# Four stages behind the front of an audio tower put into one section, with the stages' ends and starts interleaved

### What does this kernel compute?

```python
h = layernorm(patches(x) @ W.T + b) * gamma + beta            # tokeniser
low = causal_conv(h) + conv_b; hid = LN(low + sqrt_beta**2*(h-low) + h)
q, k, v = heads(hid)                                           # 8 heads of 8
s = q @ k.T / sqrt(8); p_ = softmax(masked s); dist = sqrt(clip((total - cumsum(p_)) * |i-j|, 0))
p = softmax(s * clip(exp(-softplus(gamma) * dist), 1e-5, 1e5)); p[first row] = 0
h = h + (p @ v) @ out_w.T + out_b                              # attention
x = LN(h)
w = softmax((x @ W_x) @ W_slice / temp)                        # 8 heads, 64 slices
st = (w.T @ (x @ W_fx)) / (w.sum(rows) + 1e-5)
h = h + (w @ softmax(st Wq (st Wk).T / 8) @ (st Wv)) @ W_out   # FFN
h = h + window_attention(LN(h))                                # windows of 64
t = LN(h); c = top-2 of softmax(t @ router.T), normalised
h = h + t + sum_e c[e] * (gelu(t @ w1[e]) @ w2[e] + b2[e])     # experts (MoE)
```

### What was edited?

The four stages become functions that give back their engines' steps, and one block calls them for each engine in a written order. The last batches of a stage and the first of the next stand between each other. The moments' roots are taken in two groups of batches for each layer norm. The FFN's weights are folded in the first batches of attention, into tiles that lie in columns of `W` which the front used, or beside it. Five tiles of the FFN and four of the window stage get their zeros by DMA from rows of `W` that hold zeros; `kq`, `vo` and `kq_fx` lie in attention's `PT`. The inverse sums of attention lie in `oT`. The banks of PSUM of the last two stages are numbered anew. The 32 fill matmuls ahead of the last two stages go. The result is stored in two parts, of twelve batches and of four.

```diff
-        def layer_stats(tag, eps, on_the_way=False):
+        def measure(st, batches):
+            rows = range(batches.start * TT, batches.stop * TT)
+            for row in rows:
+                last = nc.vector.bn_stats(parts_of_rows[:, row, :], h_all[:, row, :])
+            st.link(last)
+            for row in rows:
+                last = nc.vector.bn_aggr(moments[:, row, :], parts_of_rows[:, row, :])
+            st.link(last)
+        def variances(dve, batches, kept=0):
+            if kept:
+                dve.wait_ge(kept_moments, kept)
+            nc.vector.tensor_scalar(rows_of(var, batches), moments[:, batches.start * TT:batches.stop * TT, 1],
+                                    1e-5, None, ALU.add).then_inc(has_var, 1)
+        def row_roots(act, n, batches):
+            act.wait_ge(has_var, n + 1)
+            nc.scalar.activation(rows_of(std, batches), rows_of(var, batches), ACT.Ln).then_inc(has_std, 1)
+            act.wait_ge(has_std, 2 * n + 1)
+            nc.scalar.activation(rows_of(std, batches), rows_of(std, batches), ACT.Exp, scale=-0.5).then_inc(has_std, 1)
...
+                def fold_small():
+                    t_.matmul(psum[0:D, BANK_KQ, 0:D], w("fk_w"), w("fq_w"), start=True, stop=True)
+                    t_.matmul(psum[0:D, BANK_VO, :], w("fv_w"), w("fout_w"), start=True, stop=True).then_inc(fw_tensor, 1)
...
+            def sync(sp, done):        # of the FFN; the window stage has one like it, with six transfers
+                zeros = w("x_w", P)[D:P, 0:2 * ROWS]
+                sp.wait_ge(done.sem, done.done(B - 1))
+                for tile in (xT[D:P], VO[D:P], stT[D:P], mixT[D:P], aT[D:P]):
...
+                    for at in range(0, flat.shape[1], 2 * ROWS):
+                        sp.dma_start(flat[:, at:at + 2 * ROWS], zeros).then_inc(zeroed, 16)
...
-                    fill(X_BANK, 16)
-                    pe.wait_ge(ready, 3)
-                    pipeline(pe, step, 3, 2)
+                return step
...
+            @block.tensor
+            def _(pe):
+                fold_small()
+                alone(attn, -2, -1)
+                scores(0, 0, range(2, len(BANKS)))
+                fold_wide()
+                scores(1, 1, range(0, 2))
+                scores(1, 1, range(2, len(BANKS)))
+                fold_mix()
+                scores(2, 0, range(0, 2))
+                alone(attn, 1, 2)
+                turns(pe, attn, 2, B - 2)
+                alone(attn, B - 2, B + 1)
+                pe.wait_ge(ffn_ready, 1)
+                alone(ffn, -2, -1)
+                pe.wait_ge(attn_copied.sem, attn_copied.done(B - 1, 1))
+                alone(ffn, -1, 0)
+                last_values(B - 1, 1)
+                projection(B - 1, 1)
+                alone(ffn, 0, 1)
+                pe.wait_ge(attn_added.sem, attn_added.done(B - 1))
+                alone(ffn, 1, 2)
+                turns(pe, ffn, 2, B - 2)
+                alone(ffn, B - 2, B)
+                pe.wait_ge(win_ready, 4)
+                alone(win, -3, -1)
+                ffn_scores(B - 1, 1)
+                alone(win, -1, 0)
+                ffn_transposed(B - 1, 1)
+                ffn_attended(B - 1, 1)
+                ffn_rows(B - 1, 1)
+                alone(win, 0, 1)
+                pe.wait_ge(ffn_at["h_added"].sem, ffn_at["h_added"].done(B - 1))
+                alone(win, 1, 2)
+                turns(pe, win, 2, B - 4)
+                alone(win, B - 4, B)
+                pe.wait_ge(moe_ready, 1)
+                alone(moe, -3, -1)
+                alone(win, B, B + 1)
+                alone(moe, -1, 0)
+                alone(win, B + 1, B + 2)
+                alone(moe, 0, 2)
...
+            @block.scalar
+            def _(act):
...
+                row_roots(act, 4, EARLY3)
+                alone(win, B - 1, B)
+                moe_x(0, 0)
+                alone(win, B, B + 1)
+                moe_tanh(0, 0)
+                moe_x(1, 1)
+                moe_tanh(1, 1)
+                alone(win, B + 1, B + 2)
+                row_roots(act, 5, LATE3)
+                a.preload_act_table_set("gelu_and_others")
+                alone(moe, 0, 2)
...
+            @block.gpsimd
+            def _(pool):
+                attn_gpsimd(pool)
...
+                pool.wait_ge(ffn_ready, 1)
+                alone(ffn, -2, 0)
+                win_prepare(attn_added)
+                moe_prepare()
+                alone(ffn, 0, 2)
...
+            @block.vector
+            def _(dve):
+                keep_small()
+                masked(0, 0)
+                running_sums(0, 0)
+                distances(0, 0)
+                masked(1, 1)
+                keep_wide()
+                running_sums(1, 1)
+                distances(1, 1)
+                scaled(0, 0)
+                keep_mix()
...
+                turns(dve, attn, 2, B - 2)
+                alone(attn, B - 2, B - 1)
+                scaled(B - 2, 0)
+                shifted(B - 2, 0)
+                measure(st, range(0, 7))
+                heads_outputs(B - 3, 1)
+                added(B - 3, 1)
+                dve.wait_ge(attn_added.sem, attn_added.done(B - 3))
+                measure(st, range(7, B - 2))
+                variances(dve, EARLY)
+                ffn_prepare()
+                scaled(B - 1, 1)
+                shifted(B - 1, 1)
+                row_factors(dve, st, 0, EARLY)
+                ffn_norm(0, 0)
+                heads_outputs(B - 2, 0)
+                added(B - 2, 0)
+                ffn_norm(1, 1)
+                ffn_top(0, 0)
+                ffn_sums(0, 0)
+                heads_outputs(B - 1, 1)
+                added(B - 1, 1)
+                dve.wait_ge(attn_added.sem, attn_added.done(B - 1))
+                measure(st, LATE_ROWS)
+                variances(dve, LATE_ROWS)
+                alone(ffn, 0, 1)
+                row_factors(dve, st, 1, LATE_ROWS)
+                moe_prepare()
+                alone(ffn, 1, 2)
+                turns(dve, ffn, 2, B - 2)
...
```

More of the change, by code:

```diff
@@ L165, in build @@
         moment_steps, kept_moments = sem("moment_steps"), sem("kept_moments")
-        measured_before = []
-        def layer_stats(tag, eps, on_the_way=False):
[L170 to L214, removed]
@@ L362, in stage_signals, with alone, turns, pipeline @@
             return mine
-        def pipeline(engine, step, ahead, behind):
-            def alone(b):
+        def alone(step, first, end):
+            for b in range(first, end):
                 step(b, b % 2, lambda k: 0 <= b + k < B)
[L369 to L372, removed]
+        def turns(engine, step, first, end):
+            with engine.Fori(first // 2, end // 2) as i:
                 for u in range(2):
                     step(2 * i + u, u, lambda k: True)
-            for b in range(2 * end, B + behind):
-                alone(b)
+        def pipeline(engine, step, ahead, behind):
+            first, end = 2 * ((behind + 1) // 2), 2 * ((B - ahead) // 2)
+            alone(step, -ahead, first)
+            turns(engine, step, first, end)
+            alone(step, end, B + behind)
         def normed(dve, turn, into, b, signal):
@@ L650, in _, with attention_stage @@
                     soft_gammas(dve)
-        with ExitStack() as ctx:
+        front_ctx.close()
+        def attention_stage(ctx):
             S = sb(ctx, "S", [P, 2, PACKED])
@@ new lines, in gpsimd @@
+            def gpsimd(pool):
+                g = nc.gpsimd
+                g.memset(out_wb[:], 0.0)
+                g.memset(oT[:], 0.0)
+                g.memset(Ex[:, :, PACKED:], 0.0).then_inc(prepared, 1)
+                pool.wait_ge(prepared, 1)
+                g.memset(oT[D:D + 1], 1.0).then_inc(prepared, 1)
+                pool.wait_ge(prepared, 2)
+                g.memset(logit_w[:], 0.0)
+                g.memset(mix_w[:], 0.0)
+                g.memset(vo_w[:], 0.0).then_inc(fold_zeroed, 1)
@@ new lines, in measured, with step @@
+                def measured(b, u):
+                    row_moments(dve, 0, b, u, parts, small, at["h_added"])
+                def step(b, u, there):
+                    if there(-1):
+                        attention(b - 1, 1 - u)
+                    if there(1):
+                        less_top(b + 1, 1 - u)
+                    if there(-1):
+                        keep_ow(b - 1, 1 - u)
+                    if there(-2):
+                        measured(b - 2, u)
+                    if there(2):
+                        normalised(b + 2, u)
+                    if there(0):
+                        slice_means(b, u)
+                    if there(1):
+                        weight_sums(b + 1, 1 - u)
+                    if there(-1):
+                        added(b - 1, 1 - u)
@@ L1319, in build, with win_stage @@
+                return step, prepare, normalised, less_top, weight_sums, attention, keep_ow, added, measured
+            return sync, tensor, scalar, gpsimd, vector, at, ready
```

(154 more changed lines are left out.)

1790 lines of the change are left out of this document (860 added, 930 removed).

### What does the profiler show before the change?

The page is one execution under the profiler, slowest core; times in us unless marked ns, Lnnn a source line. Parts: engine busy times, 40 slices in busy tenths (PEclk is TensorE's granted clock), DMA queues, the critical chain, the costliest instruction groups (busy, mean ns, idle before and its releaser), DMA issues. The chain is left out here.

```text
span 951.5 us, 18121 instructions
## 1 busy us (share of the span) xinstructions
PE 738.2 (78%) x5402; PEld 597.9 (63%) x5414; DVE 717.6 (75%) x2305; ACT 574.2 (60%) x1340; POOL 112.0 (12%) x99
## 2 busy tenths in 40 slices
PE   7988825677776888886745999999858898777786
PEld 5766624666765777775632676667635666546676
DVE  5788578899999999996355777777537889757774
ACT  2555457898999999998301655566514666433332
POOL 2112000000000000000000121111104555300000
PEclk8999965899999778887856999999978999889998
DMA  4305010000010000000000000000000000000001
GB/s 151 122 22 185 2 11 4 6 7 6 6 8 7 7 6 6 6 3 6 1 1 1 1 1 0 0 0 0 1 1 1 0 0 1 1 1 0 0 1 45
DMA packets 54328, 14.86 MB, mean 16 GB/s; under 512 B 51088, under 2 KB 53264, under 8 KB 53392
## 3 DMA queue, kind: packets, MB, share of 16 engines
q1 hardware_dynamic: 54288, 14.37, 6.2%
HBM read 6.89 MB, written 1.05 MB: 8 GB/s over the span
## 5 line engine op out<-in xcount | busy, mean ns | idle before, releaser
L717 PE MATMUL psum<-QK,Qd 128*128 (+12 forms) x512 | 101.3, 357 | 39.0 <-DVE top L874 36.9
L717 PEld LDWEIGHTS psum<-QK,Qd 128*128 128x128 f32 x512 | 93.9, 233 | 50.4 <-DVE top L874 33.9
L745 PE MATMUL psum<-PT,Vm 128*128 128x128 f32 (+1 forms) x512 | 95.5, 343 | 9.2 <-issue 7.1
L1220 POOL TENSOR_TENSOR Wn<-Wn,winv 128x1024 f32<-128x1024 f32 x16 | 30.4, 1901 | 539.4 <-DVE winv L1259 539.4
L786 ACT ACTIVATE Ex<-S,top 128x256 f32<-128x256 f32 (+15 forms) x256 | 80.3, 395 | 15.2 <-DVE top L874 15.1
L745 PEld LDWEIGHTS psum<-PT,Vm 128*128 128x128 f32 x512 | 79.1, 201 | 16.1 <-issue 10.1
L796 ACT ACTIVATE Ex<-Ex,scale 128x256 f32<-128x256 f32 (+15 forms) x256 | 78.1, 398 | 11.3 <-DVE Ex L893 11.3
L874 DVE CUSTOM_DVE_ANT_0 S<-psum,causal 128x256 f32<-128x256 f32 (+15 forms) x256 | 61.4, 296 | 26.6 <-PE psum L717 17.0
L883 DVE TENSOR_TENSOR_SCAN Ex<-tables_sb,Ex 128x2176 f32<-128x2176 f32 x16 | 75.0, 4685 | 5.0 <-ACT Ex L786 5.0
L729 PE MATMUL psum<-W,S 128*128 128x128 f32 x384 | 60.7, 321 | 5.3 <-ACT PT L829 2.9
L729 PEld LDWEIGHTS psum<-W,S 128*128 128x128 f32 x384 | 55.8, 173 | 7.2 <-issue 3.1
(11 more groups left out here) (291 smaller groups left out, 1739.2 us busy)
## 6 DMA issues: line engine op xcount, KB each, us to landing
tables_sb<-tables SPq DMA_DIRECT2D x1, 2176.0 KB, 8.2
chunks<-x_chunks SPq DMA_DIRECT2D x16, 128.5 KB, 2.1
Qd<-S SPq DMA_DIRECT2D x2, 1024.0 KB, 4.9
Vm<-S SPq DMA_DIRECT2D x2, 1024.0 KB, 4.6
Qd<-QK SPq DMA_DIRECT2D x128, 8.0 KB
W<-weights SPq DMA_DIRECT2D x1, 1842.0 KB, 12.6
Vm<-V SPq DMA_DIRECT2D x32, 32.0 KB, 2.3
out<-h_all SPq DMA_DIRECT2D x1, 1024.0 KB, 3.9
```

Of the source, the lines that this page charges most:

```text
L717: last = t_.matmul(psum[:, (u * NB + n) % 2, at:at + SPAN[j]], Qd[:, u, j].rearrange("p h q -> p (h q)"), QK[:, bass.ds(b * ROWS, SPAN[j]) ...
L745: last = t_.matmul(psum[:, 6 + u, kb * P:ROWS], vm[kb], mine, start=(h == 0 and kb == 0), stop=(h == H - 1 and kb == 0), skip_group_check= ...
```

### How long did it take before?

| what | value |
|---|---|
| time, three runs | 953.0 us (952.85 to 955.46) |
| the profiled execution, its own time / its span | 953.28 us / 951.5 us |
| busy in the span: PE, DVE, ACT, POOL | 738.2 (78%), 717.6 (75%), 574.2 (60%), 112.0 (12%) us |
| attention, 127 to 436 us: PE / DVE busy, clock | 221.95 / 281.24 of 309 us, 0.84 |
| FFN, 520 to 680 us: PE / DVE busy, clock | 150.83 / 119.01 of 160 us, 1.00 |
| windows, 718 to 820 us: PE / DVE busy, clock | 90.64 / 88.03 of 102 us, 0.98 |
| experts, 850 to 951 us: PE / DVE busy, clock | 79.45 / 66.13 of 101 us, 0.96 |
| store of the result (1024 KB), issue to landing | 3.9 us |
| matmuls of 512 columns that only fill (L220) | 140, 50.0 us |

### What was expected?

The prediction took hand-overs between stages to bound the kernel where the change acts. Its terms summed 34 + 13 + 9 + 1 - 2 = 55 us, so 953 becomes 898 us, range 887 to 911.

### Faster or slower?

New time over old: 0.9444, so faster.

| | before | changed |
|---|---|---|
| time, median of four | 953.19 us (952.85 to 955.46) | 900.95 us (898.46 to 903.46) |
| ratio, 95% interval | | 0.9444 (0.9426 to 0.9462) |
| profiled execution, own time / span | 953.28 / 951.5 us | 898.46 / 896.5 us |

The kernel is 52.2 us faster. The profiled execution is the fastest of the four, so the traces differ by 55.0 us, about 3 us more than the medians. The page of the changed kernel first: busy time, then the granted clock in forty slices. Against the table of before, PE has 22.9 us less and DVE 6.6 us less, and the span 55.0 us less: most of what went was waiting, not work.

The account below looks back on a forecast made before the run.

Parts of the forecast that it names:

- The kernel is bound by its hand-overs where the change acts: Between stages: engines wait at hand-overs; in the first gap TensorE is busy 21.48 of 44 us at clock 0.54.
- First hand-over, 36 us less and 2 taken back for GpSimd's preparation: Attention to FFN: first weight transposes ready at 484.5, not 520.5; 2 us lost as GpSimd prepares before the second batch's weights.
- Second hand-over, 13 us less: FFN to window stage: projections and keys ready by the last FFN addition, first bias at about 703, not 716.6.
- Third hand-over, 9 us less: Window stage to experts: normalising, ranking and choosing move ahead; weighting starts at about 842, not 851.2.
- two more table loads of ScalarE: Third hand-over: two more ScalarE table loads are on the way to the first weighting; no separate size given.
- Early folding costs attention 2 us, the shorter last store gives 1: Attention's front loses 2 us to folding, most hidden in idle time; at the kernel's end the store gives 1 us.
- The way to the other side: In-order queues block each other and front folding delays all 16 attention batches, ending at 960 us; slower by over 0.3%: 0.02.

### Why the prediction held, and which of its steps missed

The main cause: behind the front, every engine ended one stage before any began the next, and the three gaps between the stages held moments, weight folding, memsets and the lone first batches of a pipeline. The change takes that work out of the gaps or lays it beside the last batches of the stage ahead. Most of it is at the first hand-over: from attention's last output to the second FFN weight copy the trace had 57.0 us and has 19.0. With only this hand-over put back in series the kernel took 917.62 us against 900.95, and with the weight folding put back there as well 925.35. So of 52.2 us, 16.7 belong to mixing and hidden moments there and 7.7 to early folding. The second hand-over in series cost 6.4 us, the third 2.9, the latter within the noise. If the parts add, 18.5 us remain for what no run took alone: zeros by DMA, fill matmuls and section borders gone, and the shorter last store (2.1 us in the trace). Distances in single traces put 9.3 us of them at the first hand-over: with mixing and early folding both undone, attention's last output and the second FFN weight copy lie 47.7 us apart and not 57.0. The prediction of 898 us lay 3 us under the median, and its range of 887 to 911 held it.

**The kernel is bound by its hand-overs where the change acts.** Right. The stretches inside attention, FFN and experts changed by less than 1 us each. The window stage's own stretch fell by 1.9 us, which no step of the sum foresaw.

**First hand-over, 36 us less and 2 taken back for GpSimd's preparation.** The net 34 us came out as 38.0, and both parts were mis-sized. The first weight copy came 41.6 us earlier, not 36. Part of that is TensorE at the higher of its two clock levels. Its second logits and first weight transposes, in the changed kernel and in the kernel before:

```profile
476.10 1.94 PE L1065 MATMUL psum<-W,ffn_xT 128*128 128x512 f32 x4
...
477.88 1.04 PE L1075 MATMUL psum<-W,Wn 128*128 128x128 f32 x8
```

```profile
514.97 3.78 PE L1068 MATMUL psum<-logit_w,ffn_xT 128*128 128x512 f32 x4 [0.47 <-ACT ffn_xT L1202]
...
518.54 1.92 PE L1078 MATMUL psum<-W,Wn 128*128 128x128 f32 x8
```

That is 2.7 us less. The granted clock was 1.00 from 474 to 484 us in the changed kernel, behind 5.4 us of attention's last products; before, it was 0.50 from 514 to 518 us, and TensorE had been idle for 8.2 us ahead of the first FFN batch and for 3.2 us ahead of the second. Then 4.5 us, not 2, were lost again: the second weight copy came 15.1 us behind the first, where it was 10.7 before. The reason given for this loss was wrong. The timelines of GpSimd and of VectorE in the changed kernel:

```profile
484.38 0.32 POOL L1721 MEMSET experts<- 128x1 f32 x8
485.44 1.90 POOL L1223 TENSOR_TENSOR Wn<-Wn,winv 128x1024 f32<-128x1024 f32 x1 [0.73 <-DVE winv L1258]
```

```profile
488.24 0.16 DVE L199 TENSOR_TENSOR rstd<-std,W 128x4 f32<-128x4 f32 x1 [2.88 <-ACT std L193]
...
490.02 0.42 DVE L1812 TENSOR_SCALAR expand_sb<-W 24x512 bf16<-24x512 f32 x1
490.36 0.40 DVE L1272 TENSOR_REDUCE row_stat<-psum 128x4 f32<-128x256 f32 x1
```

GpSimd has finished its memsets at 484.70 and waits 0.73 us for VectorE's inverse sums. What is late is VectorE: between 488.24 and 490.36 it does the experts' casts before the first FFN batch's attention. With those casts moved elsewhere the distance of the first two weight copies fell from 15.1 to 13.2 us and the kernel took 896.44 us. So 1.9 of the 4.5 us belong to VectorE's casts; the other 2.6 were not taken apart.

**Second hand-over, 13 us less** because the first window bias would follow the last FFN addition by some 3 us. In the gap 13.4 us went, as foreseen. Not foreseen: the last FFN batch, with window work between its operations, takes 2.6 us longer from its weight copy to its addition; with this hand-over put back in series it takes only 0.4 us longer. The timelines of VectorE and GpSimd show 1.7 of the 2.6 us:

```profile
656.85 2.15 DVE L1279 TENSOR_TENSOR A<-A,row_stat 128x256 f32<-128x256 f32 x1
```

```profile
656.80 1.90 POOL L1502 TENSOR_TENSOR Kd<-Kw,W 128x1024 f32<-128x1024 f32 x1 [13.12 <-ACT Kw L1475]
```

The product `A` takes 0.43 us everywhere else; here it starts 0.05 us behind GpSimd's `Kd` and ends 0.3 us behind it, and TensorE waits for it with the next transposes. The Trainium skill, "SBUF — State Buffer", section "Who interferes with whom", states that a VectorE instruction with two SBUF inputs contends with a GpSimd instruction that reads SBUF, that the port pair they share is an exclusive lock, and that issue order decides who is blocked. The trace agrees: 2.15 us for 0.43 us of work beside 1.90 us of `Kd`.

**Third hand-over, 9 us less.** This is the term that was mis-sized most: the trace has 4.3. The prediction counted from the last window addition and took its place for given. In truth the last window batch waits, on each engine's queue, for the experts' first work. TensorE and ScalarE of the changed kernel:

```profile
775.88 0.61 PE L1618 MATMUL psum<-W,moe_xn 128*64 128x128 f32 x2 [2.38 <-issue]
776.96 1.02 PE L1625 MATMUL psum<-W,moe_xT 128*128 128x8 f32 x4 [0.47 <-ACT moe_xT L1705]
...
778.24 1.91 PE L1392 MATMUL psum<-W,Aw 128*128 128x128 f32 x8
...
785.50 1.02 PE L1625 MATMUL psum<-W,moe_xT 128*128 128x8 f32 x4 [1.28 <-ACT moe_xT L1705]
786.38 0.61 PE L1415 MATMUL psum<-W,On 128*64 128x128 f32 x2
```

```profile
787.98 0.21 ACT L1709 ACTIVATE lead<-lead 128x16 f32<-128x16 f32 x1 [2.53 <-DVE lead L1748]
788.11 0.36 ACT L1470 ACTIVATE OnT<-psum 64x256 f32<-64x256 f32 x1
```

ScalarE has exponentiated the last window batch at 775.22, but its transposes (L1392) start at 778.24, behind the experts' transposes and logits: 8.6 us behind the last window bias, where it was 5.9 with this hand-over in series. The transposes of the batch's output (L1415) stand behind the next experts' logits (16.7 against 11.8 us behind the bias), its copy on ScalarE (L1470) behind a tanh (18.4 against 12.5), and the addition behind VectorE's choice of experts: 21.0 us against 14.0. So 7 of the 8.6 us by which this batch grew, from 12.4 us in the kernel before, belong to the mixing. The other 1.6 are there in series too, where the 32 products of TensorE with `AwT` took 2.39 us and not the 1.42 of before, at a granted clock of 0.50 from 781 to 789 us. In series the first weighting came only 2.2 us later.

The prediction's other reason, two more table loads of ScalarE, was hardly on the path, though three more came (four loads, where the kernel before had one). Behind each of the first two, ScalarE still waits some 2.5 us for VectorE; the last two (792.47 to 795.27) lie mostly beside eight expert products of TensorE (791.24 to 794.86). With one load in place of four, and the first choice moved behind it, the first weighting stayed at 28.5 us behind the bias and the kernel at 900.70 us.

**Early folding costs attention 2 us, the shorter last store gives 1.** Attention's end moved by 0.9 us, which includes the FFN logits laid into it; the end behind the last addition, where the store lies, gave 2.1 us.

**The way to the other side**, engines blocked by each other and every attention batch slowed, up to 960 us: the blocking is real at the second and third hand-overs, where mixing made the last batch of the stage ahead 2.2 and 6.9 us longer than it is in series. Inside attention only the second batch took longer, 21.8 us from the first addition to its own in place of 20.6; the next ones kept their 20.6 us.

That the sum came so close was partly luck: the first term was 4 us too small while the third was 4.7 us too large, and the 1.9 us of the window stage, which has two lengths in kernels with the same loop, were in no term.

### What carries over to other kernels?

In this kernel the gap between two software pipelines held work that only it needed, plus one filling of the next pipeline. Put the constant work and the moments elsewhere first: early folding gave 7.7 us, and of the 16.7 us for mixing and hidden moments, the moments and roots alone filled 8.5 us of the series. No run took the mixing without the moments. When batches of two stages are interleaved on in-order engines, measure the old stage's last batch as well as the new one's first: at the third hand-over the experts' first weighting came 9.1 us closer to the last window addition, and that addition came 6.9 us later. Work laid "somewhere early" should go into a stretch where that engine has been idle, not into the filling of a pipeline: 2.1 us of casts there made the first FFN period 1.9 us longer.

### What was not expected of the hardware?

- Row roots on ScalarE at the third hand-over loaded a table twice, once for the logarithm and once for the exponential. The changed kernel's timeline of ScalarE:

```profile
788.48 1.28 ACT L191 ACT_TABLE_LOAD   x1
...
792.25 0.21 ACT L191 ACTIVATE std<-var 128x6 f32<-128x6 f32 x1 [2.48 <-DVE var L185]
792.47 1.28 ACT L193 ACT_TABLE_LOAD   x1
793.77 0.21 ACT L193 ACTIVATE std<-std 128x6 f32<-128x6 f32 x1
793.99 1.28 ACT L1937 ACT_TABLE_LOAD   x1
```

  The Trainium skill, "ScalarE: Activation LUTs", section "Table sets: the hidden batching unit", counts one load for a logarithm and an exponential behind it, as one set has both. Here, behind a tanh, one load stands ahead of the logarithm and a second, also of 1.28 us, between the two; in the kernel that does the tanh later the pair (790.75 and 790.99) has none. The measurement decides: what stands ahead of the pair matters. The third load shown is the gelu's, which the kernel asks for.

- Code that no edit touched differs by microseconds between traces: attention's last output starts at 475.08 us in the changed kernel, and at 475.12, 476.54, 476.89 and 479.27 us in four others with the same attention and first hand-over up to there. The window stage has two lengths from first to last bias, 100.3 us and 101.5 to 102.8 us, in kernels with the same loop. Differences under 3 us were therefore read from distances between marks, and even these rest on one trace of each kernel.
